# A 17-bit key sort across 128 partitions: its cross-partition stages with TensorE transpositions

### What is the reference?

```python
E = 103125
def _L2_gnn_ref(x, edge_index, ...):
    src, dst = (edge_index[0], edge_index[1])
    ...
    seg_max = jax.ops.segment_max(diff, dst, num_segments=n)
    ...
def _L0_gnn_ref(x, edge_index, ...):
    nodes = jnp.concatenate([src, dst])
    nbr = jnp.concatenate([dst, src])
    order = jnp.lexsort((nbr, nodes))
    nbrs = nbr[order].reshape(N, deg)
    ...
x = _layernorm(x + _L0_gnn_ref(x, edge_index, ...))   # then L1, L2, L3
```

### What does the change do?

The area is now used 896 columns wide, as seven blocks of 128 columns. A key's column within a block holds bits 0 to 6, its partition bits 7 to 13, its block bits 14 to 16. For each round k from 8 to 17 the seven blocks are transposed by TensorE into two PSUM banks, the stages s >= 7 run along the columns, and the blocks are transposed back: 20 transpositions of the whole area (`turn_keys`). No stage moves data across partitions on VectorE any more. The first stage after a transposition reads PSUM: one operand is copied to SBUF (`other_key`), then minimum and maximum follow. That stage, and the one before each transposition, run in two halves of four and three blocks, each half with a semaphore of its own. Sign flips go before the transposition, by half. Where a stage ahead of a transposition has no flip, a `memset` of one column raises the semaphore. On TensorE two pair parts stand behind each of the 20 turns, where all 39 ran in one row. The last turn brings the area back to the old order, and the last seven stages are 1024 columns wide.

```diff
+KB = 7
+TURNS = 2 * (SORT_BITS - KB)
+BLOCKS = -(-E // (P * P))
+HALF_A, WIDTH = 4 * P, BLOCKS * P
...
+            def turn_keys(n):
+
+                source = keys[sum(1 for k, s in STAGES if k < KB + 1 + n // 2 or (k == KB + 1 + n // 2 and n % 2 and s >= KB)) % 2]
+                for half in range(2):
+                    pe.wait_ge(keys_sorted, 2 * n + (2 if n == TURNS - 1 else half + 1))
+                    b = bank[4 + 2 * (n % 2) + half]
+                    for i in range(4 if half == 0 or n == TURNS - 1 else BLOCKS - 4):
+                        block = source[:, 4 * half + i:SF:8] if n == TURNS - 1 else source[:, (4 * half + i) * P:(4 * half + i + 1) * P]
+                        mm = pe.transpose(b[:, i * P:(i + 1) * P], block, ident[:, :])
+                    mm.then_inc(keys_turned, 1)
...
-            for j, part in pair_parts:
+            def pair_part(j, part):
...
+            for n in range(TURNS):
+                turn_keys(n)
+                for j, part in pair_parts[2 * n:2 * n + 2]:
+                    pair_part(j, part)
...
+            step(dve.tensor_scalar(pair_sign[:, 0:1], bit_sign[:, 0:1], -1.0, None, ALU.mult))
+            step(dve.tensor_scalar(pair_sign[:, 7:8], bit_sign[:, 6:7], -1.0, None, ALU.mult))
+            step(dve.memset(keys[1][:, WIDTH:SF], PAD_KEY))
...
-            for j in range(len(STAGES)):
-                exchange(j, False)
+            def least_and_most(source, target, in_psum=False, half=0):
+                (lo, hi), (new_lo, new_hi) = source, target
+                if in_psum:
+
+                    kept = other_key[:, 512 * (half or 0):512 * (half or 0) + 512]
...
+                    step(dve.tensor_copy(held, hi))
+                    hi = held
+                dve.tensor_tensor(new_lo, lo, hi, ALU.min).then_inc(dve_step, 1)
+                dve.tensor_tensor(new_hi, lo, hi, ALU.max).then_inc(dve_step, 1)
+                steps[0] += 2
...
+            for j, (k, s) in enumerate(STAGES):
+                old, new = keys[j % 2], keys[1 - j % 2]
+                across_blocks, in_rows = s >= 2 * KB, k == SORT_BITS and s < KB
+                width = SF if in_rows else WIDTH
+                stride = 2 ** (s if s < KB else s - KB)
+                if s == k - 1 and k <= KB:
+                    signs_in_blocks(old, k)
+                from_psum = k > KB and (s == k - 1 or s == KB - 1)
+                turned_next = (k > KB and s == KB) or (KB <= k < SORT_BITS and s == 0)
+                if not from_psum and not turned_next:
+                    if across_blocks:
+                        exchange_blocks(s, old[:, 0:HALF_A], old[:, HALF_A:WIDTH], new)
+                    else:
+                        least_and_most(paired(old[:, 0:width], stride), paired(new[:, 0:width], stride))
+                    dve.wait_ge(dve_step, steps[0])
+                    continue
+                left, right = old[:, 0:HALF_A], old[:, HALF_A:width]
+                if from_psum:
+                    n = turns[0]
+                    turns[0] += 1
+                    left, right = bank[4 + 2 * (n % 2)][:, 0:HALF_A], bank[5 + 2 * (n % 2)][:, 0:width - HALF_A]
...
+                for half, (part, out_part) in enumerate(((left, new[:, 0:HALF_A]), (right, new[:, HALF_A:width]))):
+                    if from_psum:
+                        dve.wait_ge(keys_turned, 2 * n + half + 1)
+                    if across_blocks:
+                        exchange_blocks(s, left, right, new, half, in_psum=from_psum)
+                    else:
+                        least_and_most(paired(part, stride), paired(out_part, stride), from_psum, half)
+                    if turned_next:
+                        dve.wait_ge(dve_step, steps[0])
+                        flips = signs_of_half(new, k + 1, half) if s == 0 else []
+                        for view, by in flips:
+                            last_flip = dve.tensor_scalar(view, view, by, None, ALU.mult)
+                        (last_flip if flips else dve.memset(mark[:, :], 0.0)).then_inc(keys_sorted, 1)
+                dve.wait_ge(dve_step, steps[0])
```

More of the change, by code:

```diff
@@ L97 @@
 B_, ABSB, SGN, POSB, NEGB, EX2, EX4, CH, SH, W0R, W0I, W1R, W1I = range(16, 42, 2)
+assert BLOCKS == 7 and EF <= WIDTH and SORT_BITS == KB + 10
 assert EP * EF == E and LAST == 1 and GW[-1] == P
@@ L347, in gnn_kernel @@
         dve_step = sem("dve_step")
+        keys_sorted, keys_turned = sem("keys_sorted"), sem("keys_turned")
         firsts_ready, firsts_stored = sem("firsts_ready"), sem("firsts_stored")
@@ L724, in _ @@
                 mm.then_inc(a_ready, 1)
+            for n in range(TURNS):
+                turn_keys(n)
+                for j, part in pair_parts[2 * n:2 * n + 2]:
+                    pair_part(j, part)
+            assert len(pair_parts) <= 2 * TURNS
             pe.wait_ge(firsts_ready, 2)
@@ L1464, in exchange, with paired @@
                     flip_partitions(new, bit_sign[:, k - 9:k - 8])
-            for j in range(len(STAGES)):
-                exchange(j, False)
+            turns = [0]
+            def paired(view, stride):
+                v = view.rearrange("p (b two s) -> p b two s", two=2, s=stride)
+                return v[:, :, 0, :], v[:, :, 1, :]
+            def least_and_most(source, target, in_psum=False, half=0):
+                (lo, hi), (new_lo, new_hi) = source, target
+                if in_psum:
+                    kept = other_key[:, 512 * (half or 0):512 * (half or 0) + 512]
+                    if len(hi.shape) == 3:
+                        held = kept[:, 0:hi.shape[1] * hi.shape[2]].rearrange("p (b s) -> p b s", s=hi.shape[2])
+                    else:
+                        held = kept[:, 0:hi.shape[1]]
+                    step(dve.tensor_copy(held, hi))
[3 more added lines that the diff above has]
+                steps[0] += 2
@@ new lines, in keep, with exchange_blocks, of, to @@
+            def keep(source, target):
+                dve.tensor_copy(target, source).then_inc(dve_step, 1)
+                steps[0] += 1
+            def exchange_blocks(s, left, right, out, half=None, in_psum=False):
+                def of(j):
+                    return (left if j < 4 else right)[:, (j % 4) * P:(j % 4 + 1) * P]
+                def to(j, n=1):
+                    return out[:, j * P:(j + n) * P]
+                if s == 2 * KB + 2:
+                    least_and_most((left[:, 0:3 * P], right[:, 0:3 * P]), (to(0, 3), to(4, 3)), in_psum, half)
+                    keep(of(3), to(3))
+                elif s == 2 * KB + 1:
+                    if half != 1:
+                        least_and_most(paired(left, 2 * P), paired(to(0, 4), 2 * P), in_psum, half)
+                    if half != 0:
+                        least_and_most((of(4), of(6)), (to(4), to(6)), in_psum, half)
+                        keep(of(5), to(5))
+                else:
+                    if half != 1:
+                        least_and_most(paired(left, P), paired(to(0, 4), P), in_psum, half)
+                    if half != 0:
+                        least_and_most((of(4), of(5)), (to(4), to(5)), in_psum, half)
+                        keep(of(6), to(6))
@@ new lines, in flip, with signs_in_blocks @@
+            def flip(view, by=-1.0):
+                step(dve.tensor_scalar(view, view, by, None, ALU.mult))
+            def signs_in_blocks(keys_now, k):
+                if k == 1:
+                    flip(keys_now[:, 0:WIDTH].rearrange("p (b two s) -> p b two s", two=2, s=2)[:, :, 0, :])
+                elif k < KB:
+                    flip(keys_now[:, 0:WIDTH].rearrange("p (b four s) -> p b four s", four=4, s=2 ** (k - 1))[:, :, 1:3, :])
+                else:
+                    lo, hi = paired(keys_now[:, 0:WIDTH], P // 2)
+                    flip(lo, bit_sign[:, 0:1])
+                    flip(hi, pair_sign[:, 0:1])
@@ new lines, in signs_of_half @@
+            def signs_of_half(keys_now, k, half):
+                cols = slice(0, HALF_A) if half == 0 else slice(HALF_A, WIDTH)
+                if k < 2 * KB:
+                    return [(keys_now[:, cols], pair_sign[:, k - KB:k - KB + 1])]
+                if k == 2 * KB and half == 0:
+                    even, odd = paired(keys_now[:, cols], P)
+                    return [(even, bit_sign[:, 6:7]), (odd, pair_sign[:, 7:8])]
+                if k == 2 * KB:
+                    return [(keys_now[:, 4 * P:5 * P], bit_sign[:, 6:7]), (keys_now[:, 5 * P:7 * P], pair_sign[:, 7:8])]
+                if k == 2 * KB + 1:
+                    return [(keys_now[:, P:3 * P] if half == 0 else keys_now[:, 5 * P:6 * P], -1.0)]
+                if k == 2 * KB + 2:
+                    return [(keys_now[:, 2 * P:4 * P] if half == 0 else keys_now[:, 4 * P:6 * P], -1.0)]
+                return [(keys_now[:, 0:4 * P], -1.0)] if half == 0 else []
@@ new lines, in _ @@
+            for j, (k, s) in enumerate(STAGES):
[10 more added lines that the diff above has]
```

(15 more changed lines are left out.)

### Where does the old version spend its time?

How to read it: one execution, slowest core, us unless ns; L and a number is a source line. 1 busy time by engine, 2 the same in 40 slices (tenths; PEclk the granted TensorE clock), 3 DMA queues, 4 the chain that set the end, 5 groups by cost and what they waited for, 6 DMA issues and landing times.

```text
span 3050.3 us, 43434 instructions
## 1 busy us (share of the span) xinstructions
PE 1921.7 (63%) x15828; PEld 1417.0 (46%) x15828; DVE 2389.9 (78%) x4179; ACT 688.4 (23%) x1353; POOL 1235.4 (41%) x1034
## 2 busy tenths in 40 slices
PE   6500799999988944333333333333367499989992
PEld 5400455554545623333233223222345498889882
DVE  7999755232799866888888888988733899999994
ACT  3100344210016501111111111111112244434440
POOL 0000300330003006777777777777764000006993
PEclk9755799999799955555555555555568699999996
DMA  1000211233221004555555555555531000000001
GB/s 46 0 0 0 83 77 81 77 95 136 90 114 41 11 14 116 153 152 152 152 152 154 145 148 153 144 151 142 153 91 27 1 2 2 2 2 24 2 2 43
DMA packets 156711, 238.69 MB, mean 78 GB/s; under 512 B 68034, under 2 KB 85076, under 8 KB 154125
## 3 DMA queue, kind: packets, MB, share of 16 engines
q10 hardware_dynamic: 58176, 105.93, 10.9%
q0 software_dynamic: 32576, 59.60, 8.6%
q1 hardware_dynamic: 65805, 71.03, 7.0%
HBM read 152.80 MB, written 83.65 MB: 78 GB/s over the span
## 4 chain that ended last, share of the span: by engine, by line
PE 33%; POOL 28%; DVE 20%; issue 12%; DMA 5%; ACT 1%; POOLq 0%; SPq 0%; ACTq 0%; DVEq 0%
POOL shared L607 21%; POOL T L635 7%; PE bank L775 7%; PE bank L1037 5%; PE bank L1030 4%; PE bank L899 4%; DVE sort_memory L1447 3%; PE bank L778 3%; DVE sort_memory L1448 3%; PE bank L751 2%; DMA shared<-table,idx 2%; DMA idx<-m_dram 2%; PE bank L691 1%; PE bank L693 1%; DVE sort_memory L1434 1%
## 5 line engine op out<-in xcount | busy, mean ns | idle before, releaser
L607 POOL DMA_INDIRECT shared<-table,idx x808 | 814.1, 1008 | 406.5 <-issue 237.7
L858 PE MATMUL bank<-ident,shared 128*128 128x128 f32 x808 | 225.3, 434 | 665.6 <-DMA shared<-table,idx 665.6
L635 POOL DMA_INDIRECT T<-row_scan,last_row x50 | 259.4, 5188 | 726.0 <-DMA row_scan<-T 711.4
L858 PEld LDWEIGHTS bank<-ident,shared 128*128 128x128 f32 x808 | 144.4, 217 | 746.2 <-DMA shared<-table,idx 741.4
L1642 DVE TENSOR_TENSOR_SCAN shared<-shared,bank 128x512 f32<-128x512 f32 x202 | 258.5, 1280 | 171.4 <-PE bank L858 133.5
L1037 PE MATMUL bank<-shared,R 128*128 128x216 f32 (+1 forms) x1500 | 344.5, 360 | 0.0
L1211 ACT ACTIVATE shared<-bank 128x512 f32<-128x512 f32 x202 | 120.6, 597 | 943.2 <-PE bank L866 935.4
L1862 DVE TENSOR_TENSOR R<-R,doubled_memory 99x1368 bf16<-99x1368 bf16 x350 | 298.6, 853 | 0.0
L1030 PE MATMUL bank<-R 99*128 99x75 bf16 x6300 | 279.9, 200 | 24.8 <-issue 14.4
L1030 PEld LDWEIGHTS bank<-R 99*128 99x128 bf16 x6300 | 256.4, 99 | 73.6 <-issue 47.5
L1307 ACT ACTIVATE shared<-bank 128x450 f32<-128x450 f32 x350 | 195.8, 562 | 297.9 <-PE bank L1030 296.5
(11 more groups left out here) (351 smaller groups left out, 2969.5 us busy)
## 6 DMA issues: line engine op xcount, KB each, us to landing
shared<-restart_max ACTq DMA_DIRECT2D x202, 256.0 KB, 3.7
scan<-shared ACTq DMA_DIRECT2D x202, 256.0 KB, 3.4
shared<-count_dram SPq DMA_DIRECT2D x10, 2812.5 KB, 9.9
count_dram<-shared SPq DMA_DIRECT2D x7, 2812.5 KB, 8.6
shared<-table,idx POOLq DMA_INDIRECT x808, 3.5
idx<-m_dram SPq DMA_DIRECT2D x202, 2.0 KB
T<-keep_rows SPq DMA_DIRECT2D x2, 1575.0 KB
row_scan<-T SPq DMA_DIRECT2D x12, 256.0 KB, 3.1
```

The lines of the kernel that those rows point to most:

```text
L607: pool.indirect_dma_start(rows[:, s, j, :], None, table_dram, bass.IndirectOffsetOnAxis(ap=idx[s][:, j:j + 1], axis=0))\
L635: pool.indirect_dma_start(whole_rows[:, t, :], None, row_scan, bass.IndirectOffsetOnAxis(ap=last_row[:, t:t + 1], axis=0))\
L858: mm = pe.transpose(bank[s][:, j:512:4], rows[:, s, j, :], ident[:, :])
```

### How fast was the old version?

| what | before |
|---|---|
| median of 3 runs | 3060.06 us (3055.92 to 3062.81) |
| the profiled execution's own time | 3052.2 us |
| its span | 3050.3 us |
| VectorE busy over the span | 2389.9 us, 78% |
| TensorE busy over the span | 1921.7 us, 63% |
| VectorE, 30 to 60 us | busy 29.06 of 30.00 us |
| TensorE, 60 to 107 us | busy 47.00 of 47.00 us, clock 1.00 |
| TensorE, 107 to 160 us | busy 9.28 of 53.00 us, clock 0.61 |
| first minimum of the sort (line 1447) starts | 29.29 us |
| TensorE's wait for `first_cols` (line 1479) after its last pair part | 190.4 us |

### What happened to the run time?

Faster: a run takes 1.4% less time than it did.

The changed kernel takes 3014.82 us (median of 4 runs, 3011.51 to 3018.45) against 3057.99 us of the kernel before (4 runs): ratio 0.9863, 95% interval 0.9835 to 0.9892, 43 us less. Timed again on another chip, both were a little faster and stood the same way: 3008.65 against 3051.55 us, ratio 0.9875, 0.9849 to 0.9900.

A forecast was written before the change was run, and what follows sets the result against it. VectorE was taken to bound the sort, with everything behind waiting: 44 us less own work, minus 18 for turn waits and 9 for pair parts, gives 17 us, less 1 or 2 for preparation: 3045 us, range 3024 to 3059.

The forecast's parts named there:

- The bottleneck and the one-for-one carry: From the sort's first minimum to the cast, VectorE is the bound (67.87 of 70 us); a shorter sort moves the end equally.
- VectorE's own work: In the sort: plain stages 142 us, halves ahead of turns 39, behind turns 48; 230 us in all, 44 us less.
- The prediction's own rule: Price of a sort stage on VectorE: about 1.04 ns a column for a minimum, plus 0.26 us fixed cost a stage.
- The wait of each turn: VectorE waits at each turn for TensorE's transpositions: about 0.9 us a turn, 18 us in all.
- The halves: At each turn, VectorE's work on the second half hides 1.0 us of about 2.2 us for four transpositions with hand-overs.
- The clock: TensorE runs at half clock for much of the sort, since it idles until the first turn and in later gaps.
- The pair parts: Two behind each turn, 4 us at full clock and 8 at half, delay next turns in rounds 8 to 12: 9 us.
- The sum: Whole kernel: 44 - 18 - 9 = 17 us gained, less 1 or 2 for the preparation; 3045 us.
- the preparation: Preparation cost taken off the gain: 1 or 2 us; the prediction says no more of it.
- The way to a slower time: Clock stays half, pair parts hold six rounds' turns (24 us), halves' small operations cost 25 us more: 3072 us; slower 0.08.

### Why the prediction missed: the right mechanism, with the turn priced as a product and VectorE's half stages too dear

**What made the time 43 us shorter.** VectorE bounds the sort, and everything behind the sort waits for it. Its own work there fell from 273.4 to 220.0 us, and only 13.1 us came back as waiting for transpositions: 40.3 us in the trace, 43 in the medians (the interval of the ratio is 33 to 50 us). The gain has two halves of about the same size. With the area kept 1024 columns wide and all else as changed, the kernel took 3031.24 us beside 3008.65 for the changed kernel and 3051.55 for the one before on the same chip. So 20 us come from putting plain stages and turns in place of the stages across partitions, and 23 us from sorting seven blocks instead of eight. Each of these medians is uncertain by several us; the traces of the same kernels, with sorts of 273.8, 253.1 and 233.3 us, give 20.7 and 19.8 us.

**The bottleneck and the one-for-one carry: right.** The prediction said that VectorE bounds the stretch and that a shorter sort moves the end by as much. The cast behind the sort starts 39.85 us earlier and the span is 40.6 us shorter; in the traces of eight executions, of both kernels and of variants with longer and shorter sorts, the cast starts between 258.60 and 302.72 us, and the time from the cast to the end stayed between 2743.0 and 2750.0 us, with no trend.

**VectorE's own work: right in kind, 9 us too dear.** The prediction priced it at 230 us. Measured is 220.0. The plain stages were right (1.2 us; the 128 x 448 minimum and maximum take 625 and 619 ns and overlap). The 20 stages behind a turn were put at 2.4 us and take 2.17, the 19 ahead at 1.7 or 2.35 and take about 1.5 and 2.3. On 256 and 192 columns, too, the maximum starts before the minimum has ended (starts 0.34 and 0.27 us apart, durations 0.42 and 0.35). The prediction's own rule, 1.04 ns a column for each operation and 0.26 us a stage, gives 1.45 us for a stage ahead of a turn in two halves without flips; 1.55 us was measured, so the rule was good and what was put on top of it for small operations was too much. (The 1.04 ns do not follow from durations of one size; the minima of 512 and 1024 columns, 692 and 1225 ns, give them.) By class, the stages behind a turn came out 4.5 us cheaper, those ahead 3 us, and the rest 1 to 2 us.

**The wait of each turn: the step that failed.** The prediction had "about 0.9 us a turn, 18 us in all". It came from a row in which VectorE waited 0.89 us for one 128 x 128 operation of TensorE at the slow clock. The prediction took it for a transposition and put four at 2.2 us, some 0.44 us for each further one. On TensorE that row is this, in the kernel before:

```profile
306.67 0.80 PE L728 MATMUL bank<-ident,first_cols 128*128 128x128 f32 x2 [190.39 <-DVE first_cols L1479]
```

It is a plain f32 product with the identity, with two records; the change uses transpositions, with one record each. With plain products in the turns, seven blocks took 3.13 us at the slow clock, 0.45 us each, so the price was right for a product. Seven transpositions take 1.55 us there, 0.22 us each, and 0.76 us at the fast clock. A turn at the slow clock of which VectorE's second half hides nothing therefore cost 1.27 us and not 2.2. Leaving out the three turns that pair parts held up, VectorE waited 5.2 us for the other 17 together: none or 0.15 to 0.35 us a turn, and 0.6 to 1.3 in the last three. With plain products put in place of the transpositions, the very thing that the prediction priced, the waits rose from 13.1 to 32.2 us, near the 27 us forecast for all waits, and the kernel took 3033.32 us where the kernel before took 3051.66 on the same chip.

By the Trainium skill, page "TensorE: Matmul & The Clock Gate", section "Terms", the transposition mode is four times faster for FP32. The direction agrees with this case, the factor does not: 1.56 against 0.76 us for seven blocks is a factor of two, and the measurement decides.

**The halves: right in kind.** The prediction let the second half's work hide 1.0 us of each turn. When TensorE waited for both halves, the waits rose from 13.1 to 26.8 us and the kernel took 3025.4 us. So without the halves a third of the gain in the sort would be lost. They hide 1.0 us of 1.27 at the slow clock and 0.7 of 0.82 at the fast one, four fifths of a turn.

**The clock: right for part of the turns, and of little weight.** Half clock was expected for much of the sort. The mean granted clock was 0.74 to 0.84 between 60 and 230 us. A turn behind a long run of stages, entered after TensorE had idled for 5 us, ran at the slow level (1.68 us for seven blocks), and one entered straight from pair parts ran at the fast one (0.76 us); later turns lay between. Without the overlap of the halves a turn costs VectorE 1.27 us at the slow level and 0.82 at the fast one. From these two, an estimate: the clock can move twenty turns by 9 us at most, and the turns missed by 13 although several did run slow. The clock alone therefore does not explain the miss.

**The pair parts: right in cause and size.** "Another 9 us" was said for pair parts that hold up turns in the short rounds, 8 to 12. Three rounds were held up, 8 to 10, and their waits of 3.39, 3.04 and 1.42 us come to 7.9 us. With the parts moved ahead of the long runs the waits fell from 13.1 to 9.2 us in total and the sort by 4.2 us.

**The sum.** Forecast were 44 - 18 - 9, less 1 or 2 for the preparation: about 15 us. Measured in the sort are 53.4 - 5.2 - 7.9 = 40.3 us, less 0.5 us of later start. Of the 25 us between them, 13 belong to the price of the turns, 9 to own work, 1 each to pair parts and preparation; rounding is the rest. Neither of the two large terms alone would have left the range of 3024 to 3059 us: with the turns set right the forecast would have been 3032, with own work set right 3036, with both 3023.

The way to a slower time that the prediction named (small operations dearer than the fixed cost, half clock throughout, six rounds held up) did not come about: three rounds were held up, the clock was 0.74 to 0.84, and the half stages were cheaper than put. Its 3072 us do not follow from its terms either: 15 us more for pair parts and 25 for small operations, on top of a forecast of 3045, make 3085.

### What carries over to other kernels?

Price an operation from a row of that very operation: a transposition and a plain f32 product with the identity look alike in shape, and their record counts (one or two for a block) tell them apart. When another engine is put into a serial chain, work it out as its time less what the chain can do meanwhile; splitting the stage in two halves hid 14 of 19.5 us of round trips here, counted without the turns that pair parts held up. And if other work is placed between hand-overs, put it where the chain is busy longer than that work lasts. Here a turn that stood behind two pair parts in TensorE's program cost VectorE up to 3.39 us of waiting.

### What did the runs show of the hardware?

- An f32 transposition of 128 x 128 streams at 0.11 us at the fast clock and 0.22 us at the slow one (0.76 and 1.55 us for seven), a plain f32 product with the identity at 0.22 and 0.45 us (1.56 and 3.13 us for seven). A single record of a transposition lasts longer, 356 ns on average, so the records overlap.
- A full round trip, from VectorE's last operation ahead of the turn to its copy of the first four transposed blocks, left VectorE idle for 0.82 us where the transpositions ran at the fast clock and for 1.27 us where they ran at the slow one.
- A copy from PSUM is no faster than a minimum of the same size (424 ns each on 128 x 256). Groups by form of the changed kernel, VectorE, 0 to 620 us:

```profile
L1507 DVE COPY sort_memory<-bank 128x192 f32<-128x192 f32 x16 | 5.6, 348 | 0.0
...
L1542 DVE TENSOR_SCALAR sort_memory<-sort_memory 128x448 f32<-128x448 f32 x6 | 2.3, 389 | 0.2
...
L1608 DVE TENSOR_SCALAR sort_memory<-sort_memory 128x256 f32<-128x256 f32 x3 | 0.9, 294 | 0.1
...
L1507 DVE COPY sort_memory<-bank 128x384 f32<-128x384 f32 x1 | 0.6, 558 | 0.7 <-PE bank L727 0.7
```

From PSUM, 192 more columns cost the copy 210 ns (348 to 558); from SBUF, 192 more cost a sign flip, which also has one input, 95 ns (294 to 389). The Trainium skill, page "VectorE: DVE Perf Modes", section "Why PSUM operands drop a tier", says that an operand in PSUM caps f32 work at the basic rate. These rows agree: 1.09 ns a column from PSUM, like the 1.04 of a two-input minimum from SBUF, and 0.5 for the flip.
